# Rates of an expert layer handled in parts of 1024 and 512 columns, alpha ahead of gate

### Which function is being tuned?

```python
for _ in range(NUM_ITER):                        # 2
    ctx = concatenate([integrated, v])
    shared_ctrl = gelu(ctx @ w_s1 + b_s1) @ w_s2 + b_s2
    x_shared, v_shared = inl(shared_ctrl, integrated, v, mu)
    # the two chosen experts of each token, in the same way: x_r, v_r, weighted by top_p
    x_next = sw * x_shared + (1 - sw) * x_r
    v_next = sw * v_shared + (1 - sw) * v_r
    halt = sigmoid(gelu(x_next @ w_h1 + b_h1) @ w_h2 + b_h2)
    refined = gelu(x_next @ w_f1 + b_f1) @ w_f2 + b_f2
    integrated = integrated + halt * refined * integration_weight
    v = v_next
# inl: alpha, beta, gate = sigmoid, softplus, sigmoid of the three parts of ctrl
#   v_next = alpha * v - beta * (x - mu);  x_next = x + DT * gate * v_next
```

### What was edited?

The rates' passes on VectorE (3 x 512 columns) are split into j = 0, 1 (1024 columns) and j = 2 (512 columns); the beta passes on GpSimd are split too (512 + 512, or 1024 + 512). The products of the second iteration come as alpha, gate for each j instead of gate, alpha. The routing weight is multiplied in ahead of the gate, one j at a time. All four MERGE strings are new: the new steps need places, and the others were placed anew with them. Of the strings only a part is shown.

```diff
@@ -67,35 +67,36 @@
 MERGE = {
     "pe": (
...
     "vec": (
-        "SSSSSSSSSSKKKKKKMMMSSMSSSMSSSMSSSMSSSMSMSSSSMMFFMFMKKKKMFMFMMMMMMMFMMGFMSMFMGMSGMGMGMFMFFM"
...
-        "FFMMGMGGMMGMGMGGGMFFMMMFMGMFGMMMFMFMMMFGXXMGGGGXXFFFFFFFGGGGGGGXXFFOOOGOGOO"
+        "SSSSSSSKSKKKKKMMMSSSSGSSSSSMSSSSFMSSSSMMSMMSSSMMMFFMKKKKMMFFMMMMMMMMMMFMFMSGMGMGGMSFFMSSFM"
...
+        "FXXMFMFFOFMGMMFMGFMGMMGGGMGGGMMFFMMMGFFMGMMFGMXXFMMFMMMFGGGGXXFFFFFFGGGGGFFGFFGGGGGFFXXOOO"
+        "OOGGO"
     ),
...
@@ -297,7 +298,7 @@
 
         def last_product(turn):
             c, it = TURNS[turn]
-            return pe0.at("alpha", c, it, 2) if it else pe0.at("gate", c, it, 2)
+            return pe0.at("gate", c, it, 2)
 
         block = ctx.enter_context(nc.Block())
 
@@ -361,7 +362,7 @@
             for c in (2, 3):
                 sp.wait_ge(*vec0.at("masked", c - 2, 1, MC - 1))
                 masks(c)
-                sp.wait_ge(*vec0.at("share_w", c - 2))
+                sp.wait_ge(*vec0.at("share_w", c - 2, 1))
                 weights(c)
 
             for n in range(TILES // 4):
@@ -562,7 +563,7 @@
                                 yield
                         products = [("beta", j) for j in range(3)]
                         products += [(kind, j) for j in range(3)
-                                     for kind in (("gate", "alpha") if it else ("gate",))]
+                                     for kind in (("alpha", "gate") if it else ("gate",))]
                         for kind, j in products:
                             n = take(kind, c, it, j)
                             o = {"alpha": 0, "beta": 1, "gate": 2}[kind] * D
@@ -769,9 +770,9 @@
                             use(SOFTPLUS)
                             act.wait_ge(*pe0.at("beta", c, it, j))
                             if j == 0 and it:
-                                act.wait_ge(*vec0.at("gated", c, 0))
+                                act.wait_ge(*vec0.at("gated", c, 0, 1))
                             elif j == 0 and c >= 2:
-                                act.wait_ge(*vec0.at("twice", c - 2))
+                                act.wait_ge(*vec0.at("twice", c - 2, 1))
                             elif j == 0 and lane == 1:
                                 act.wait_ge(*pool0.at("w_lo", 4))
                             nc.scalar.activation(beta[lane][:, j, :], psum[:, banks.of("beta", c, it, j), :],
@@ -779,7 +780,7 @@
                                                  ).then_inc(*act0.one("beta", c, it, j))
                             yield
                         for j in range(3):
-                            for kind in (("gate", "alpha") if it else ("gate",)):
+                            for kind in (("alpha", "gate") if it else ("gate",)):
                                 use(EXP_TANH, GELU_TANH)
                                 act.wait_ge(*pe0.at(kind, c, it, j))
                                 if kind == "alpha":
@@ -1051,7 +1052,7 @@
                         if it == 0:
                             vec.wait_ge(*act0.at("xT", c // 2))
                             if c >= 2:
-                                vec.wait_ge(*pool0.at("pull", c - 2))
+                                vec.wait_ge(*pool0.at("pull", c - 2, 1))
                         else:
                             vec.wait_ge(*vec0.at("cur", c))
                         V.tensor_scalar(er[:], state, scal(C_MU), -2.0 if it else -1.0, ALU.subtract,
@@ -1072,13 +1073,14 @@
                             if k == 0:
                                 vec.wait_ge(*vec0.at("share"))
                             vec.wait_ge(*act0.at("beta", c, 0, 0))
-                            vec.wait_ge(*pool0.at("share", c))
+                            vec.wait_ge(*pool0.at("share", c, 1))
                             if c >= 2:
                                 vec.wait_ge(*pool0.at("v_lo", c - 2))
                             V.scalar_tensor_tensor(ve[:], be[:, 0, :], scal(C_SHARE), be[:, 1, :], ALU.mult,
                                                    ALU.add).then_inc(*vec0.one("vel_0", c))
                             yield
                             vec.wait_ge(*vec0.at("vel_0", c))
+                            vec.wait_ge(*pool0.at("share", c, 2))
                             V.tensor_tensor(ve[:], ve[:], be[:, 2, :], ALU.add
                                             ).then_inc(*vec0.one("vel_1", c))
                             yield
@@ -1086,44 +1088,53 @@
                             vec.wait_ge(*vec0.at("err", c, 0))
                             V.tensor_tensor(ve[:], ve[:], er[:], ALU.mult).then_inc(*vec0.one("vel", c))
                             yield
-                            vec.wait_ge(*act0.at("gate", c, 0, 2))
-                            if c == 1:
-                                vec.wait_ge(*pool0.at("w_lo", 3))
-                            V.scalar_tensor_tensor(al[:], ga[:], 1.0, be[:], ALU.add, ALU.mult
-                                                   ).then_inc(*vec0.one("gated", c, 0))
-                            yield
-                        else:
-                            vec.wait_ge(*act0.at("alpha", c, 1, 2))
-                            V.scalar_tensor_tensor(al[:], al[:], 1.0,
-                                                   ve[:].unsqueeze(1).to_broadcast([P, 3, CH]), ALU.add,
-                                                   ALU.mult).then_inc(*vec0.one("kept", c))
-                            yield
-                            vec.wait_ge(*vec0.at("kept", c))
-                            vec.wait_ge(*pool0.at("pull", c))
-                            V.tensor_tensor(al[:], al[:], be[:], ALU.add).then_inc(*vec0.one("twice", c))
-                            yield
-                            vec.wait_ge(*vec0.at("twice", c))
-                            V.scalar_tensor_tensor(al[:], ga[:], 1.0, al[:], ALU.add, ALU.mult
-                                                   ).then_inc(*vec0.one("gated", c, 1))
-                            yield
-                            vec.wait_ge(*vec0.at("gated", c, 1))
-                            vec.wait_ge(weight_loaded[lane], 16 * (k + 1))
-                            V.tensor_tensor(al[:, 1:3, :], al[:, 1:3, :], route_w[:, lane], ALU.mult
-                                            ).then_inc(*vec0.one("share_w", c))
-                            yield
-                            vec.wait_ge(*vec0.at("share_w", c))
-                        vec.wait_ge(*vec0.at("gated", c, it))
-                        if it:
-                            vec.wait_ge(*pe0.at("h1", c, 0))
-                        elif c >= 2:
-                            vec.wait_ge(*pe0.at("h1", c - 2, 1))
-                        V.scalar_tensor_tensor(nx[:], al[:, 0, :], scal(C_SHARE), al[:, 1, :], ALU.mult,
-                                               ALU.add).then_inc(*vec0.one("sum_0", c, it))
-                        yield
-                        vec.wait_ge(*vec0.at("sum_0", c, it))
-                        V.tensor_tensor(nx[:], nx[:], al[:, 2, :], ALU.add
-                                        ).then_inc(*vec0.one("sum_1", c, it))
-                        yield
+
+                        for part, js in enumerate((slice(0, 2), slice(2, 3))):
+                            n = js.stop - js.start
+                            if it == 0:
+                                vec.wait_ge(*act0.at("gate", c, 0, js.stop - 1))
+                                if c == 1 and part == 0:
+                                    vec.wait_ge(*pool0.at("w_lo", 3))
+                                V.scalar_tensor_tensor(al[:, js], ga[:, js], 1.0, be[:, js], ALU.add,
+                                                       ALU.mult).then_inc(*vec0.one("gated", c, 0, part))
+                                yield
+                            else:
+                                vec.wait_ge(*act0.at("alpha", c, 1, js.stop - 1))
+                                V.scalar_tensor_tensor(al[:, js], al[:, js], 1.0,
+                                                       ve[:].unsqueeze(1).to_broadcast([P, n, CH]),
+                                                       ALU.add, ALU.mult
+                                                       ).then_inc(*vec0.one("kept", c, part))
+                                yield
+                                vec.wait_ge(*vec0.at("kept", c, part))
+                                vec.wait_ge(*pool0.at("pull", c, part))
+                                V.tensor_tensor(al[:, js], al[:, js], be[:, js], ALU.add
+                                                ).then_inc(*vec0.one("twice", c, part))
+                                yield
+                                vec.wait_ge(*vec0.at("twice", c, part))
+                                vec.wait_ge(weight_loaded[lane], 16 * (k + 1))
+                                V.tensor_tensor(al[:, part + 1, :], al[:, part + 1, :],
```

(86 more changed lines are left out.)

### Where does the old version spend its time?

One profiled execution on the slowest core, in us unless ns is written; L12 is line 12 of the kernel. 1 busy time (PEld: TensorE's weight loads), 2 busy tenths in 40 slices (PEclk: granted clock), 3 DMA queues, 4 the chain that ended last, 5 costly groups with the idle time before them and its releaser, 6 DMA issues.

```text
span 415.8 us, 6506 instructions
## 1 busy us (share of the span) xinstructions
PE 360.5 (87%) x2512; PEld 148.5 (36%) x2536; DVE 311.7 (75%) x386; ACT 312.1 (75%) x364; POOL 130.7 (31%) x116
## 2 busy tenths in 40 slices
PE   0586589999999998999998998989999869999984
PEld 0131223444333333334433333434334324444432
DVE  5778777999978877789899996999957740061775
ACT  1476545777998988668669998768888968768892
POOL 3717386004033933002100786104014870006000
PEclk9995559999999999999999999999999969999999
DMA  7000341000000000000003700000000000000001
GB/s 279 0 1 3 113 144 62 2 2 1 2 1 2 0 2 1 2 2 2 3 2 101 215 26 2 2 25 2 2 0 2 1 0 2 0 2 2 1 2 50
DMA packets 8253, 10.96 MB, mean 26 GB/s; under 512 B 1512, under 2 KB 5696, under 8 KB 8224
## 3 DMA queue, kind: packets, MB, share of 16 engines
q1 hardware_dynamic: 7776, 10.18, 7.8%
q10 hardware_dynamic: 448, 0.38, 0.3%
HBM read 9.39 MB, written 1.13 MB: 25 GB/s over the span
## 4 chain that ended last, share of the span: by engine, by line
PE 40%; DVE 10%; ACT 6%; issue 4%; POOL 3%; ACTq 0%; DVEq 0%; POOLq 0%
PE psum L591 6%; PE psum L595 6%; PE psum L593 6%; PE psum L490 5%; PE psum L505 4%; PE psum L475 3%; DVE half_max L1009 3%; ACT probs L746 3%; DVE hid L1067 2%; PE psum L604 2%; PE psum L619 2%; ACT L666 2%; POOL g L1248 1%; POOL g L1244 1%; PE psum L613 1%
## 5 line engine op out<-in xcount | busy, mean ns | idle before, releaser
L1009 DVE TENSOR_REDUCE half_max<-psum 128x2 f32<-128x1024 f32 x128 | 156.2, 1220 | 40.6 <-PE psum L475 38.0
L746 ACT ACTIVATE probs<-psum 128x1024 f16<-128x1024 f32 x128 | 131.1, 1024 | 52.5 <-PE psum L490 50.6
L666 ACT ACT_TABLE_LOAD x60 | 77.0, 1283 | 3.8 <-issue 2.7
L1067 DVE TENSOR_TENSOR hid<-g,mask 128x2048 f16<-128x2048 f16 x32 | 44.0, 1391 | 30.6 <-PE psum L595 26.7
L591 PE MATMUL psum<-hid,w_hi 128*128 128x512 f16 x160 | 62.4, 390 | 3.9 <-issue 2.3
L475 PE MATMUL psum<-k_all,q_all 32*128 32x512 f16 x256 | 52.2, 402 | 12.0 <-DVE half_max L1009 11.2
L593 PE MATMUL psum<-hid,w_hi 128*128 128x512 f16 x160 | 62.2, 389 | 0.0
L595 PE MATMUL psum<-hid,w_lo 128*128 128x512 f16 x160 | 62.1, 388 | 0.0
L1244 POOL CAST g<-g 128x512 f16<-128x512 f32 x32 | 24.0, 750 | 107.2 <-ACT g L765 99.4
L490 PE MATMUL psum<-q_less,k_all 32*128 32x512 f16 x256 | 49.8, 386 | 7.0 <-ACT probs L746 6.5
L505 PEld LDWEIGHTS psum<-v_all,probs 128*128 128x128 f16 x1024 | 39.2, 96 | 30.5 <-issue 14.2
(11 more groups left out here) (149 smaller groups left out, 458.8 us busy)
## 6 DMA issues: line engine op xcount, KB each, us to landing
mask<-choice_rows SPq DMA_DIRECT2D x32, 128.0 KB, 3.6
route_w<-weight_rows SPq DMA_DIRECT2D x4, 512.0 KB, 5.0
out<-cur SPq DMA_DIRECT2D x4, 256.0 KB, 2.0
beta<-in_w SPq DMA_DIRECT2D x1, 768.0 KB, 6.2
x_tok<-in_x SPq DMA_DIRECT2D x2, 256.0 KB, 4.3
alpha<-in_w SPq DMA_DIRECT2D x1, 512.0 KB, 7.2
w<-in_w SPq DMA_DIRECT2D x1, 384.0 KB, 7.6
w<-in_w ACTq DMA_DIRECT2D x1, 336.0 KB, 4.1
```

The lines of the kernel that those rows point to most:

```text
L666: nc.scalar.add_instruction(mybir.InstLoadActFuncSet(name=nc.get_next_instruction_name(), act_func_set_id=sets[0], engine=mybir.EngineType ...
L746: nc.scalar.activation(probs[:, slot, :, :], psum[:, XB:XB + 2, :], ACT.Exp, scale=HD ** -0.5).then_inc(*act0.one("exp", U, n))
L1009: V.tensor_reduce(half_max[:, pr, n // 2, :, n % 2], psum[:, MAXB:MAXB + 2, :], AXX, ALU.max).then_inc(*vec0.one("max", U, n))
L1067: V.tensor_tensor(hid[:, m], g16[:, m].unsqueeze(2).to_broadcast([P, 2, 2, CH]), mask[:, lane, m].unsqueeze(1).to_broadcast([P, 2, 2, CH]) ...
```

### What were the times without the change?

| | |
|---|---|
| time, median of 3 runs | 418.81 us (418.1 to 420.2) |
| time of the profiled execution | 417.84 us |
| its span | 415.8 us |
| TensorE matmul busy | 360.5 us, 87% |
| VectorE busy | 311.7 us, 75% |
| ScalarE busy | 312.1 us, 75% |
| GpSimd busy | 130.7 us, 31% |
| mean granted TensorE clock | 0.953 |

### What was expected?

TensorE was taken to set the pace over most of the span (busy for 87% of it). From 418.8 us, 4.5 us won at the end and 0.4 us paid for the split gave 414.7 us, 8 in 10 between 408 and 421.

### Did it help?

Run time stayed within half a per cent, down by 0.46%.

| | before | after |
|---|---|---|
| median, 20 runs each | 417.13 us (415.20 to 420.38) | 415.62 us (412.06 to 421.87) |
| ratio to before | | 0.9954, 95% interval 0.9931 to 0.9976 |
| busy PE / DVE / ACT / POOL | 360.5 / 311.7 / 312.1 / 130.7 us | 364.1 / 307.5 / 310.7 / 127.5 us |

The change wins 0.46%, about 1.9 us.

The account below looks back on a forecast made before the run.

Parts of the forecast that it names:

- I count 4.5 us won: Behind the last tanh: 6.9 us less VectorE work, at most 7.1 us of TensorE idle to win, 4.5 us counted.
- The price of the split: VectorE's split passes, sixteen times 0.1 us more, plus four split weight passes: about 2.5 us, mostly hidden, 0.4 us counted.
- The other side: Early TensorE holes (40 to 80 us): ten more lower-clock microseconds cost 5 us; 422 us with 2 us tail win; slower: 0.22.

### Why was the prediction right in the time and wrong in the cause?

**The cause.** The gain comes from eleven steps of GpSimd's order around the last two turns, which came in with the new strings. Put alone into the kernel before, they bring it to 0.9934 of its time (interval 0.9905 to 0.9963), all that the whole change brings (0.9954, 0.9931 to 0.9976); taken back alone in the changed kernel, they leave 0.9990 (0.9956 to 1.0025). In the old order GpSimd stood for 2.5 us in front of a piece that ScalarE hadn't made, with a ready piece behind it, and then did a piece of chunk 3 (1.15 us) ahead of the shared expert's gelu of chunk 2, for which TensorE waited 2.3 us; behind that wait TensorE ran 6.8 us at the lower of its two clock levels (1.2 of 2.4 GHz). With the new steps in the old kernel both pieces have changed places, GpSimd's idle time is 1.3 us, TensorE's wait 0.6 us, and 3.4 us are at the lower level; the span between GpSimd's work on chunk 2's second hidden tile and ScalarE's last tanh shrinks from 73.06 to 70.52 us. Of these 2.5 us, 1.7 us are there when TensorE's product on the shared gelu starts; the other 0.8 us come after it, where the lower clock is. In the changed kernel the old steps cost 1.1 us of that span, with 3.4 us at the lower level there either way.

**The time.** 414.7 us were forecast and 415.6 us measured, but the kernel before took 417.1 us in 20 runs, not the 418.8 us of the first three: the win is 1.9 us by the ratio (0.46%), where 4.1 us were forecast, and it comes from a place for which the forecast had no term. That the two times lie so near each other is luck.

**The step that failed** is "I count 4.5 us won" behind the last tanh, the last rate that ScalarE makes. The forecast took 6.9 us of VectorE's work from behind it, bounded the win by the 7.1 us that TensorE is idle in the last 31 us, and picked 4.5 us. The mechanism in front of it is right: the chain of VectorE from the last tanh to the next state shrank from 8.9 to 3.1 us (2.1 us were forecast; VectorE was still adding the last part's beta when the tanh ended, and its weight pass came behind that). But from the start of the last tanh to the end the kernels take 23.5 and 23.6 us. TensorE's order puts the other lane's refinement right behind the last product, and that alone, with ScalarE's gelus and table loads, lasts until 405.4 us in the changed kernel, 9.0 us from the last tanh's start; before, chunk 3's refinement started 9.6 us behind it. The old profile showed that. These are chunk 3's first refinement matmuls in TensorE's timeline of before; the brackets hold the idle time ahead and what ended it:

```profile
401.95 1.95 PE L604 MATMUL psum<-nxt,w 128*128 128x512 f32 x4 [0.29 <-DVE nxt L1135]
```

That 0.3 us, and not TensorE's 7.1 idle microseconds, was what a shorter chain could win before another took its place. With the last turn alone handled as before, the changed kernel took 24.1 us from that tanh to the end, 0.5 us more, and its ratio was 0.9961.

**The price of the split** was put at 2.5 us of VectorE, 0.4 us of them felt. VectorE's passes over the rates and weights grew by 4.0 us, from 33.1 to 37.1 us; the four 512-column passes that add the beta part took 964 ns on average, others of that width 669 to 689. What of it is felt could not be told by taking the split out, since neither split nor new order paid alone: whole passes in the new order took 4.1% longer than before, split passes in the old order 1.5% longer.

**The other side**, more time at the lower clock early on, didn't come. From 40 to 80 us the mean granted clock is 0.73 in the changed kernel's trace and 0.72 in that of before. Over all runs the changed kernel spends less time at the lower level, 33.0 us on average against 38.0 us in 12 runs of the kernel before (39.1 us in 23 others). A microsecond there goes with 0.37 us of time in the changed kernel's runs, where the forecast counted 0.5 us.

**Open** is what each of the two moved pieces is worth, for no run has one alone, and what the rest of the change does. At a granted clock of 0.958 the changed kernel took 417.2 to 417.9 us (and 414.8 us at 0.957), and the old kernel with only the eleven steps took 414.0 to 415.5 us at 0.956; but the changed kernel reached up to 0.974 in other runs, and 412.1 us. By the ratios (0.9954 and 0.9934) the rest is worth nothing or costs a little. No run separated its parts. Most of the time at the lower level lies between 25 and 65 us: the granted clock there is 0.62 in the traces of the kernel before, with and without the eleven steps, and in that of the changed kernel (2 x 40 x 0.38 = 30 us). But it is 0.66 where the last turn alone is as before and 0.83 where the old GpSimd steps are back in the changed kernel. That the other strings win something there in some of the runs is possible and not shown.

### What carries over to other kernels?

Shortening a chain on one engine won here no more than the idle time that the chain ended on the engine that consumes it: read that number in the consumer's row, not the consumer's idle time in the whole stretch. Where engines run fixed orders, look at the head of each order. A step that waits there with a ready one behind it, or goes ahead of one that is needed sooner, can cost its time again on the engines downstream: here 1.7 us of TensorE's wait, and in the kernel before some of TensorE's clock on top. And when a change carries a new order with it, test the order piecewise in the old kernel; here eleven steps of it brought as much as the whole change.

### What did the hardware show beyond that?

GpSimd's casts of 512 columns take 0.61 us, but 1.62 us where a masking pass of VectorE starts just ahead: in the unchanged kernel VectorE's pass ran from 323.80 for 1.22 us, GpSimd's cast from 323.88 us until 325.50 us. The next such pass of VectorE, behind a GpSimd operation already under way, took 2.16 us. The Trainium skill, page "SBUF — State Buffer", section "SBUF: two separate sides", says that a GpSimd operation that reads SBUF and a VectorE operation with two SBUF inputs take a shared port pair as an exclusive lock for the whole instruction, and that the later one blocks. The trace agrees with that: the cast grew by 1.01 us, about what was left of the pass (1.14 us). It is no cause of the gain, for the stretched operations are there with the new steps too (1.61 us at 324.42 us).

The times of the changed kernel follow the granted clock closely: its 20 runs go from 412.06 us at 0.974 to 421.87 us at 0.947, a straight line through them having 0.37 us of time for each microsecond at the lower level. The unchanged kernel's 12 runs beside the experiments lie between 0.953 and 0.957 and between 415.9 and 418.2 us, 23 others between 0.944 and 0.961 and between 415.9 and 420.8 us.
